# A fused adaLN transformer block on eight cores: a new order of the query/key and value projections on TensorE, of the copies to the scratch and of the gate and output weights

## The chip, the cores and the metric

The kernel runs on the eight NeuronCores of one Trainium2 chip, four on each of its two dies. Each core works on one half of the queries of one of four sequences: core 2b+s owns every second token of sequence b, starting at s. The cores exchange nothing. The time of a run is the device time of its slowest core in microseconds (us), and the time of a kernel is the median over its runs.

Names of the engines below: TensorE (PE), VectorE (DVE), ScalarE (ACT), GpSimd (POOL) and SyncE (SP, which only issues DMAs here).

## What is computed

The reference, cut to what matters (B=4, S=512, D=512, 16 heads of 32, 8 experts of F=512, low rank R=64 on the first two experts):

```python
mod = (silu(c) @ wmod).reshape(4, 6, 1, 512)          # six rows: sa, ca, ga, sb, cb, gb
ga, gb = sign(g) * maximum(abs(g), 0.25) for each     # the two gates
h = layernorm(x) * (1 + ca) + sa
q, k, v = split((h @ W_qkv.T + b_qkv).reshape(B, S, 16, 96), 3)
q, k = rope(q), rope(k)                               # cos/sin over the head's 32 columns
p = softmax(where(causal, -10000, q @ k.T * 32**-0.5))
x = x + ga * ((p @ v) @ W_out.T + b_out)
h = layernorm(x) * (1 + cb) + sb
w = router_weights(h @ Wr)                            # zone weights, or the top two where none is in the zone
gate, up = h @ Wg[e], h @ Wu[e]                       # + (h @ Ga) @ Gb, (h @ Ua) @ Ub for e < 2
mid = silu(gate) * up
out = sum_e w[e] * (mid @ Wd[e])                      # + (mid @ Da) @ Db for e < 2
x = x + gb * out
```

## The kernel before

Every engine's program is written out by hand, instruction after instruction, in `adaln_program`; semaphores alone order one engine against another. Each engine works its list strictly in order, so an instruction that waits holds up all behind it.

**Precision.** Products run as three float32r matmuls: each operand is a high part plus a low part, and `three` (L1114 to L1116) issues high times high, high times low and low times high. ACT makes the high part of a weight (`high`, L456), DVE or POOL the low part (`low`, L682 on DVE, L358 on POOL).

**Weights.** All weights and the modulation matrix come from HBM as pieces of 128x1024 floats (512 KB; those of the low-rank `ag` are half as wide), in the order of the list `SEQ`, into a ring of six raw buffers. `piece_in` (L293) issues piece i on SP once the piece six places ahead of it in `SEQ` has been used up: for a weight that is when its low part is made, for a modulation piece when DVE has summed it. A number k in `high(k)`/`low(k)` counts `WEIGHTS`: 0 is qk 0, 1 and 2 are the values' weight, 3 to 5 are qk 1 to 3, 6 and 7 the output projection (o 0, o 1), 8 and 9 the low-rank pieces ag 0 and ag 1, and 10 on are the experts' weights. `MODS` numbers the twelve half rows of the modulation: 0 to 3 shift and scale of the first norm, 4 to 7 of the second, 8 and 9 gate ga, 10 and 11 gate gb.

**Front part.** The projections of one group of four heads (`qk_tile(g)`, keys 128x512 and queries 128x256) and of one quarter of the tokens (`value_tile(t)`) share h, which lies transposed in SBUF. For each group, ACT adds the bias (`add_bias`, L471 and L472), DVE and POOL rotate (`rotate`, L729, L733, L736, and `times_cos`, L377), ACT writes the high part (`qk_high`, L478) and POOL the low part (`qk_low`, L383). SP writes both parts to a scratch in HBM (`stack_out`, L298) and reads them back with the heads of a group side by side (`stack_in`, L311, five DMAs), so that the three products of a score lie under each other in the contraction (the tile `stk`, 96 rows; for group 2 it lies in h's place, so `hx`).

**Modulation.** `scale_mod(m)` (ACT, L503) multiplies half of a piece by silu(c), `sum_mod(m)` (DVE, L765) adds the other half, `fold(m)` (POOL, L363) folds two parts, and PE sums over partitions with ones: `mod_columns` (L1127) for m < 8, `mod_row` (L1135) for the gates. ACT copies a gate from PSUM (L598) and DVE clips it (`gate`, L780 to L783). The output weights are multiplied by gate ga on POOL before they are split (`gate_projection`, L390).

**Attention.** For a group, `scores(g, n)` (six units, L1205 and L1207) gives the scores from which DVE takes the maxima (L746, L748); `split_maxima` and `max_transpose` (L1213) bring them into `stk` through ACT (`max_rows`, L493); `scores_t(g, n)` (L1231 to L1241) computes the transposed scores less the maximum, ACT takes exponentials (`exps`, L513), and `weighted` (L1266) multiplies by the values and by ones. DVE divides (`FINISH`, L793 to L810), ACT and DVE split the result (`o_high` L530, `o_low` L819). PE's list runs `scores_t(g)` and `scores(g+1)` in turn. `project` multiplies by the output weights.

**Behind attention.** The second norm (`residual` L930, statistics, `deviation` on ACT L522, normalisation L698, transposes L1424, `h2`) leads to the experts, whose gate, up and down products run one after another on PE. Two runs of dummy matmuls (`keep_busy`, L1148) fill PE's waits in the second norm. At the end `weigh(7)` (L856, L858) adds the last expert, and SP sends the two quarters of the output.

## Time and profile before

| | |
|---|---|
| median of the runs | 275.29 us (two runs: 275.03 and 275.54) |
| the profiled execution | 272.86 us |
| its span on the slowest core (core 1) | 271.2 us |
| spans of cores 0 to 7 | 266.9, 271.2, 267.0, 271.0, 268.0, 269.7, 269.6, 270.3 us |
| mean granted clock of the cores | 0.968 to 0.985 |
| PE busy | 234.4 us (86%) |
| DVE busy | 191.6 us (71%) |
| ACT busy | 140.8 us (52%) |
| POOL busy | 57.1 us (21%) |
| DMA | 49.90 MB, mean 184 GB/s |

The profile page is that of one execution, taken on its slowest core. All times within it count from the first instruction of that core. The profiled execution took 1.7 us more than its span, and 2.4 us less than the median of the runs. A granted clock of 1 is TensorE's full 2.4 GHz, 0.5 its lower level of 1.2 GHz; values between are means over a stretch. The chain of the page goes 68% through PE, 10% through DVE, 8% through DMA and 6% through ACT.

In a timeline row stand the start, the time from the first to the last instruction merged into the row, the engine, the line, the operation, the tiles (written <- read), the count, and in brackets the idle time ahead of it and what ended that.

### The profile page before, as it was taken

How to read it: one execution, taken by the hardware profiler on the slowest of the kernel's cores; microseconds unless marked ns; L12 is line 12 of the kernel's file. 1: busy time of each engine (PE TensorE's matmuls, PEld its weight loads, DVE VectorE, ACT ScalarE, POOL GpSimd, SP SyncE). 2: the span in 40 equal slices, each digit the busy share in tenths (PEclk: the TensorE clock that was granted, in tenths of full speed). 3: DMA queues.
4: the chain of work that ended last, by engine and by line, in shares of the span. 5: the costliest groups of instructions: out<-in, count | busy, mean ns of one | idle time of the engine just before them, and what ended most of it. 6: DMA issues, size and time to landing. Idle time of an engine off the chain costs nothing.

```text
span 271.2 us, 5318 instructions; the slowest of 8 cores (266.9 to 271.2 us)
## 1 busy us (share of the span) xinstructions
PE 234.4 (86%) x1756; PEld 207.0 (76%) x1756; DVE 191.6 (71%) x307; ACT 140.8 (52%) x235; POOL 57.1 (21%) x40
## 2 busy tenths in 40 slices
PE   0067889099989889889999999999999999999993
PEld 0065678068667667779998998998989989899982
DVE  1398999369879662788898758887779657772264
ACT  2276563317757877775885345645437454531200
POOL 5043826605456972400000000000000000000000
PEclk9995999869999999999999999999999999999999
DMA  5999677979978942408489548665843667000002
GB/s 130 229 322 301 234 196 216 226 275 265 253 214 219 361 172 80 139 19 243 147 245 347 205 137 301 187 211 190 277 156 118 228 187 248 0 0 2 0 2 77
DMA packets 16299, 49.90 MB, mean 184 GB/s; under 512 B 1808, under 2 KB 3088, under 8 KB 16272
## 3 DMA queue, kind: packets, MB, share of 16 engines
q1 hardware_dynamic: 16272, 49.55, 59.1%
q8 instruction: 15, 0.25, 0.4%
q14 instruction: 12, 0.10, 0.1%
HBM read 45.88 MB, written 3.67 MB: 183 GB/s over the span
## 4 chain that ended last, share of the span: by engine, by line
PE 68%; DVE 10%; DMA 8%; ACT 6%; issue 5%; SPq 1%; DVEq 0%; ACTq 0%
PE ps L1114 18%; PE ps L1116 18%; PE ps L1115 18%; DMA stk<-qk_scratch 3%; DVE w_lo L682 3%; DMA xv<-in_x 3%; PE ps L1205 2%; DMA qk_scratch<-qkh 2%; PE ps L1266 2%; PE ps L1207 1%; ACT w_hi L456 1%; DVE probs L765 1%; PE ps L1237 1%; PE ps L1302 1%; PE ps L1231 1%
## 5 line engine op out<-in xcount | busy, mean ns | idle before, releaser
L1114 PE MATMUL ps<-hx,w_hi 128*128 128x256 f32 (+1 forms) x280 | 79.8, 285 | 0.9 <-DVE w_lo L682 0.9
L1115 PE MATMUL ps<-hx,w_hi 128*128 128x256 f32 (+1 forms) x280 | 79.5, 284 | 0.0
L1116 PE MATMUL ps<-hx,w_lo 128*128 128x256 f32 (+1 forms) x280 | 79.5, 284 | 0.0
L682 DVE TENSOR_TENSOR w_lo<-raw,w_hi 128x1024 fp32r<-128x1024 f32 x55 | 68.7, 1291 | 8.4 <-ACT w_hi L456 8.0
L456 ACT ACTIVATE w_hi<-raw 128x1024 fp32r<-128x1024 f32 (+1 forms) x62 | 61.4, 1034 | 12.2 <-PE ps L1116 5.6
L1114 PEld LDWEIGHTS ps<-hx,w_hi 128*128 128x128 f32 x280 | 52.6, 188 | 2.3 <-issue 1.4
L1115 PEld LDWEIGHTS ps<-hx,w_hi 128*128 128x128 f32 x280 | 52.6, 188 | 0.9
L1116 PEld LDWEIGHTS ps<-hx,w_lo 128*128 128x128 f32 x280 | 52.6, 188 | 0.5
L554 ACT ACTIVATE stk<-probs 128x512 fp32r<-128x512 f32 x16 | 10.1, 631 | 44.9 <-DVE probs L835 44.9
L1116 PE MATMUL ps<-w_hi,stk 128*128 128x512 f32 x72 | 28.5, 396 | 0.0
L1115 PE MATMUL ps<-w_lo,stk 128*128 128x512 f32 x64 | 25.3, 396 | 0.0
L1114 PE MATMUL ps<-w_hi,stk 128*128 128x512 f32 x64 | 25.3, 395 | 0.0
L835 DVE TENSOR_TENSOR probs<-rope,ps 128x512 f32<-128x512 f32 x16 | 11.0, 687 | 15.5 <-PE ps L1116 11.3
L840 DVE TENSOR_TENSOR stk<-probs,stk 128x512 fp32r<-128x512 f32 x16 | 11.1, 692 | 10.6 <-ACT stk L554 10.4
L358 POOL TENSOR_TENSOR w_lo<-raw,w_hi 128x1024 fp32r<-128x1024 f32 (+1 forms) x7 | 14.9, 2147 | 10.0 <-ACT w_hi L456 10.0
L1205 PE MATMUL ps<-stk 96*128 96x512 f32 (+1 forms) x24 | 9.9, 459 | 7.7 <-DMA stk<-qk_scratch 7.7
L1116 PEld LDWEIGHTS ps<-w_hi,stk 128*128 128x128 f32 x72 | 13.5, 188 | 3.3
L1141 PE MATMUL ps<-tab,xv 128*128 128x128 f32 x16 | 3.3, 391 | 14.6 <-DVE xv L698 14.6
L746 DVE TENSOR_REDUCE mx<-ps 128x1 f32<-128x512 f32 x16 | 10.7, 685 | 7.3 <-PE ps L1207 7.1
L513 ACT ACTIVATE probs<-ps 128x448 f32<-128x448 f32 (+1 forms) x24 | 12.1, 525 | 5.9 <-PE ps L1241 3.5
L503 ACT ACTIVATE probs<-raw,scT 128x256 f32<-128x256 f32 x24 | 10.7, 502 | 8.3 <-DMA raw<-in_pieces 8.3
L1141 PEld LDWEIGHTS ps<-tab,xv 128*128 128x128 f32 x16 | 3.1, 214 | 14.6 <-issue 14.6
(205 smaller groups left out, 433.2 us busy)
## 6 DMA issues: line engine op xcount, KB each, us to landing
raw<-in_pieces SPq DMA_DIRECT2D x72, 512.0 KB, 4.7
qk_scratch<-qkh SPq DMA_DIRECT2D x8, 384.0 KB, 4.8
stk<-qk_scratch SPq DMA_DIRECT2D x6, 256.0 KB, 5.5
stk<-qk_scratch SPq DMA_DIRECT2D x3, 384.0 KB, 4.1
xv<-in_x SPq DMA_DIRECT2D x4, 256.0 KB, 5.6
trig<-in_trig SPq DMA_DIRECT2D x1, 768.0 KB, 8.8
stk<-qk_scratch SPq DMA_DIRECT2D x6, 128.0 KB, 5.8
hx<-qk_scratch SPq DMA_DIRECT2D x2, 256.0 KB, 6.3
```

Source lines behind the costliest of these rows:

```text
L358: nc.gpsimd.tensor_tensor(*split_low(pool, k)).then_inc(lo_pool, 1)
L456: nc.scalar.activation(w_hi[:, k % NSLOT, 0:width(k)], raw[:, PLACE[WEIGHTS[k]] % NRAW, 0:width(k)], ACT.Copy).then_inc(hi_done, 1)
L503: nc.scalar.activation(mod_sum[:, m % 4, h, :], w[:, 2 * h, :], ACT.Copy, scale=scT[:, 2 * h:2 * h + 1])\
L513: nc.scalar.activation(probs[:, (u // 3) % 2, u % 3, 0:seen], ps[:, BT + u % 2, 0:seen], ACT.Exp, scale=SCALE)\
L682: V.tensor_tensor(*split_low(dve, k)).then_inc(lo_dve, 1)
L746: last = V.tensor_reduce(mx[:, 1, j:j + 1], ps[:, BS + u, :], AX.X, ALU.max, negate=True)
L835: V.tensor_tensor(mid[:, n % 2, :], sg[:, n % 2, :], ps[:, BU + n % 2, :], ALU.mult).then_inc(mid_done, 1)
L840: V.tensor_tensor(mid_lo[:, e % 2, 2 * c:2 * c + 2, :].rearrange("p f q -> p (f q)"), mid[:, n % 2, :], mid_hi[:, e % 2, 2 * c:2 * c + 2, ...
L1114: mm(out_ap, l_hi, r_hi, start=start and n == 0, stop=False)
L1115: mm(out_ap, l_hi, r_lo, start=False, stop=False)
L1116: last = mm(out_ap, l_lo, r_hi, start=False, stop=stop and n == len(parts) - 1)
L1205: mm(ps[:, BS + u, c0:c0 + keys], stk_of(g)[0:KHL, j, S + t * P:S + (t + 1) * P], stk_of(g)[0:KHL, j, 0:keys], start=True, stop=False)
```

## The change

It has five parts.

1. **PE's list in the front part.** Before: qk 0, v 0, qk 1, v 1, qk 2, modulation 4 and 5, scores 0.0 to 0.2, v 2, scores 0.3 to 0.5, modulation 6 and 7, qk 3, transposed maxima, v 3, the four gate rows. Now: qk 0, v 0, v 1, qk 1, v 2, qk 2, modulation 4 and 5, scores 0.0 to 0.2, qk 3, scores 0.3 to 0.5, modulation 6 and 7, v 3 with the transposed maxima in its middle. ACT's, DVE's and POOL's lists follow; on DVE, `rotate(0)` stands ahead of `low(3)`, and `rotate(2)` ahead of all maxima of group 0. `rotate(3)` stands ahead of group 1's maxima in both lists.
2. **SP's list.** Piece 14 no longer stands ahead of the first copy to the scratch, pieces 15 to 17 no longer between the stacks of groups 0 and 1. Pieces 14 and 15 now follow the copy out of group 2, 16 and 17 follow its copy in, and 18 and 19 stand between the copy out and the copy in of group 3.
3. **`SEQ`.** The pieces of o 0, o 1, ag 0 and ag 1 now come ahead of the pieces of gate gb (modulation 10 and 11).
4. **The gates.** Their parts now lie in `gates` and `gpos` instead of in the modulation's buffer. Gate ga is summed by PE in group 1 of attention, and clipped after DVE's first finish; gate gb is summed between the last two chunks of the output projection. With gate ga, the gated output weights (`high(6)`, `high(7)`) go from ACT's group 1 to its group 2, `high(8)` and `high(9)` to group 3, and the first two projections of PE's group 3 to its last two units.
5. **The end.** The last expert's second token tile is computed in two halves of 256 columns, and so weighed and sent.

```diff
-SEQ = MODS[0:4] + WEIGHTS[0:6] + MODS[4:12] + WEIGHTS[6:]
+SEQ = MODS[0:4] + WEIGHTS[0:6] + MODS[4:10] + WEIGHTS[6:10] + MODS[10:12] + WEIGHTS[10:]
...
+        LAST_PARTS = [(0, slice(0, D)), (1, slice(0, D // 2)), (1, slice(D // 2, D))]
@@ SyncE @@
                 pieces_in(8, 14)
                 sp.dma_start(masks[:, :], dram["masks"]).then_inc(mask_in, 16)
-                pieces_in(14, 15)
                 stack(0)
-                pieces_in(15, 18)
-                stack(1)
+                for part in range(2):
+                    stack_out(1, part)
+                for part in range(2):
+                    stack_in(1, part)
                 for part in range(2):
                     stack_out(2, part)
-                pieces_in(18, 20)
+                pieces_in(14, 16)
                 for part in range(2):
                     stack_in(2, part)
+                pieces_in(16, 18)
                 for part in range(2):
                     stack_out(3, part)
+                pieces_in(18, 20)
                 for part in range(2):
                     stack_in(3, part)
                 pieces_in(20, 22)
@@ GpSimd, attention @@
+                fold(8)
+                fold(9)
                 gate_projection(0)
                 gate_projection(1)
                 pool.wait_ge(mx_lo_done, NG - 1)
                 low(6)
                 low(7)
...
                 pool.wait_ge(mx_lo_done, NG)
+                fold(10)
+                fold(11)
                 for k in range(8, NW):
                     if not ON_DVE[k]:
                         low(k)
@@ ScalarE, attention @@
                 exps(0, range(2, 6))
-                for g, pieces in ((1, (6, 7)), (2, (8, 9)), (3, (10,))):
+                scale_mod(8)
+                scale_mod(9)
+                for g, pieces in ((1, ()), (2, (6, 7)), (3, (8, 9, 10))):
                     max_rows(g)
-                    exps(g, range(6))
+                    exps(g, range(2))
+                    for n in range(2, 6):
+                        if g == 3:
+                            scale_mod(10 + (n - 2) // 2, [n % 2])
+                        exps(g, [n])
+                        if g == 1 and n == 2:
+                            copy_gate(0)
                     o_high(g - 1)
                     for k in pieces:
                         high(k)
                 table_of(ACT.Sqrt)
                 o_high(NG - 1)
                 for k in range(11, EARLY - 2):
                     high(k)
                 for t in range(NQ):
                     deviation(NT + t + 1, slice(t, t + 1))
                     if t == 0:
+                        copy_gate(1)
                         high(EARLY - 2)
@@ VectorE, front part and attention @@
                 low(2)
+                rotate(0)
                 low(3)
-                rotate(0)
...
-                maxima(0, range(0, 3))
                 rotate(2)
-                sum_mod(8)
-                sum_mod(9)
-                maxima(0, range(3, 6))
+                maxima(0)
                 split_maxima(0)
-                sum_mod(10)
-                sum_mod(11)
                 modulation(1)
                 rotate(3)
                 maxima(1)
                 split_maxima(1)
-                gate(0)
+                sum_mod(8)
+                sum_mod(9)
                 for g in range(NG):
                     for n, finish_step in enumerate(FINISH):
                         finish_step(g)
                         if g + 2 < NG:
                             maxima(g + 2, range(n, n + 1 if n < 3 else 6))
                     if g + 2 < NG:
                         split_maxima(g + 2)
+                    if g == 0:
+                        gate(0)
+                    if g == NG - 2:
+                        sum_mod(10)
+                        sum_mod(11)
                     o_low(g)
@@ TensorE @@
-                for g in range(3):
-                    qk_tile(g)
-                    if g == 2:
-                        pe.wait_ge(mask_in, 16)
-                        pe.wait_ge(mod_read, 1)
-                        mod_columns(4)
-                        mod_columns(5)
-                        for n in range(3):
-                            scores(0, n)
-                    value_tile(g)
+                qk_tile(0)
+                value_tile(0)
+                value_tile(1)
+                qk_tile(1)
+                value_tile(2)
+                qk_tile(2)
+                pe.wait_ge(mask_in, 16)
+                pe.wait_ge(mod_read, 1)
+                mod_columns(4)
+                mod_columns(5)
+                for n in range(3):
+                    scores(0, n)
+                qk_tile(3)
                 for n in range(3, 6):
                     scores(0, n)
                 mod_columns(6)
                 mod_columns(7)
-                qk_tile(3)
-                max_transpose(0)
-                value_tile(3)
-                for m in range(8, 12):
-                    mod_row(m)
+                value_tile(3, lambda: max_transpose(0))
 
                 for g in range(NG - 1):
                     for n in range(6):
                         scores_t(g, n)
                         scores(g + 1, n)
+                        if n == 1 and g == 1:
+                            mod_row(8)
+                            mod_row(9)
...
                 for n in range(6):
                     scores_t(NG - 1, n)
-                    if 1 <= n <= NQ:
-                        project(n - 1, [0])
+                    if n >= 4:
+                        project(n - 4, [0])
...
                 for t in range(NQ):
                     project(t, range(1, NC - 1))
+                mod_row(10)
+                mod_row(11)
                 for t in range(NQ):
                     project(t, [NC - 1]).then_inc(out_ready, 1)
                 for t, pause in enumerate((10, 7)):
                     keep_busy(BV, pause)
+                    if t:
+                        pe.wait_ge(gate_copied, 2)
```

SP's list around the first two stacks, before (L293 is a piece, L298 a copy out, L311 the five DMAs of a copy in):

```order
L329 DMA masks<-in_masks 128x640
L293 DMA raw<-in_pieces 128x1024
L298 DMA qk_scratch<-qkh 128x768 x2
L311 DMA stk<-qk_scratch 32x4x768
L311 DMA stk<-qk_scratch 32x4x256
L311 DMA stk<-qk_scratch 32x4x512 x2
L311 DMA stk<-qk_scratch 32x4x256
L293 DMA raw<-in_pieces 128x1024 x3
L298 DMA qk_scratch<-qkh 128x768 x2
```

and the same place of the changed kernel (L301, L306 and L319 are the same three lines there):

```order
L337 DMA masks<-in_masks 128x640
L306 DMA qk_scratch<-qkh 128x768 x2
L319 DMA stk<-qk_scratch 32x4x768
L319 DMA stk<-qk_scratch 32x4x256
L319 DMA stk<-qk_scratch 32x4x512 x2
L319 DMA stk<-qk_scratch 32x4x256
L306 DMA qk_scratch<-qkh 128x768 x2
```

The piece ahead of the first copy out and the three pieces behind the first copy in are gone from here.

DVE's list around the first rotation, before (L682 is the low part of a weight, L729 to L736 the rotation, L765 a modulation sum):

```order
L682 TENSOR_TENSOR w_lo<-raw,w_hi 128x1024 x2
L729 STREAM_SHUFFLE rope<-rope 128x768
L733 TENSOR_TENSOR rope<-rope,trig 128x768
L736 TENSOR_TENSOR rope<-rope 128x768
L682 TENSOR_TENSOR w_lo<-raw,w_hi 128x1024 x2
L765 SCALAR_TENSOR_TENSOR probs<-raw,scT,probs 128x256 x4
```

and now (L701, L748 to L755 and L784):

```order
L701 TENSOR_TENSOR w_lo<-raw,w_hi 128x1024
L748 STREAM_SHUFFLE rope<-rope 128x768
L752 TENSOR_TENSOR rope<-rope,trig 128x768
L755 TENSOR_TENSOR rope<-rope 128x768
L701 TENSOR_TENSOR w_lo<-raw,w_hi 128x1024 x3
L784 SCALAR_TENSOR_TENSOR probs<-raw,scT,probs 128x256 x4
```

One low part, that of qk 1's weight, has gone from ahead of the rotation to behind it.

ACT's list from the end of the exponentials of group 3 to the first deviation of the second norm, before (L456 is the high part of a weight, L518 a table load, L530 `o_high`, L522 the deviation):

```order
L513 ACTIVATE probs<-ps 128x384
L530 ACTIVATE hx<-ht,tab 128x256
L456 ACTIVATE w_hi<-raw 128x1024
L518 ACTIVATE spare<-eps 128x1
L530 ACTIVATE hx<-ht,tab 128x128 x2
L456 ACTIVATE w_hi<-raw 128x1024 x3
L522 ACTIVATE sd<-mv,eps 128x1
```

and now:

```order
L516 ACTIVATE gates<-raw,scT 128x256
L530 ACTIVATE probs<-ps 128x384
L547 ACTIVATE hx<-ht,tab 128x256
L467 ACTIVATE w_hi<-raw 128x512 x2
L467 ACTIVATE w_hi<-raw 128x1024
L535 ACTIVATE spare<-eps 128x1
L547 ACTIVATE hx<-ht,tab 128x128 x2
L467 ACTIVATE w_hi<-raw 128x1024 x3
L539 ACTIVATE sd<-mv,eps 128x1
```

The two narrow high parts (ag 0 and ag 1) have come here from one group earlier, and a modulation half now stands ahead of each of the last four exponentials; the three high parts ahead of the deviation stand where they stood.

## Rows read from the trace of the kernel before

**Rows 1.** Windows of core 1; columns: busy us (count) PE, PEld, DVE, ACT, POOL, granted clock, DMA share, GB/s.

```profile
48.00:55.00 7.00, 0.21 (x1) 0.24 (x1) 2.02 (x5) 2.58 (x5) 5.17 (x4) 0.76 0.98 241
55.00:59.00 4.00, 4.00 (x14) 2.82 (x15) 2.88 (x5) 0.91 (x2) 0.00 (x0) 0.57 0.88 353
```

**Rows 2.** Timeline of PE, core 1, front part.

```profile
34.88 0.48 PE L1114 MATMUL ps<-hx,w_hi 128*128 128x512 f32 x1 [0.95 <-DVE w_lo L682]
...
46.16 0.95 PE L1127 MATMUL ps<-ones,probs 128*128 128x1 f32 x8
54.79 0.77 PE L1205 MATMUL ps<-stk 96*128 96x512 f32 x1 [7.68 <-DMA stk<-qk_scratch]
...
66.87 0.48 PE L1114 MATMUL ps<-w_hi,hx 128*128 128x512 f32 x1
...
69.73 1.02 PE L1135 MATMUL ps<-probs,ones 128*128 128x256 f32 x4
...
73.24 0.35 PE L1231 MATMUL ps<-stk 112*128 112x256 f32 x1 [0.25 <-ACT gates L598]
```

**Rows 3.** Timeline of SP, core 1: pieces, copies out, copies in.

```profile
39.06 0.33 SPq L293 DMA_DIRECT2D raw<-in_pieces  x1
39.48 2.76 SPq L298 DMA_DIRECT2D qk_scratch<-qkh  x2
44.48 2.21 SPq L311 DMA_DIRECT2D stk<-qk_scratch  x5
46.79 1.89 SPq L293 DMA_DIRECT2D raw<-in_pieces  x3
...
59.24 2.21 SPq L311 DMA_DIRECT2D stk<-qk_scratch  x5
```

**Rows 4.** Chain of waits, core 1, stretch 30 to 82: start, us.

```profile
46.27 8.39 DMA stk<-qk_scratch
```

**Rows 5.** Timeline of PE, core 0, its first scores.

```profile
49.92 0.77 PE L1205 MATMUL ps<-stk 96*128 96x512 f32 x1 [5.47 <-DMA stk<-qk_scratch]
```

**Rows 6.** Timeline of SP, core 0, the first copy in.

```profile
42.28 2.22 SPq L311 DMA_DIRECT2D stk<-qk_scratch  x5
```

**Rows 7.** DMAs of the tile qk_scratch, core 1: issue to landing.

```profile
DMA to landing us min/median/max: 2.6/5.3/9.7
```

**Rows 8.** DMAs of L293 (pieces), core 1, stretch 60 to 135.

```profile
DMA to landing us min/median/max: 3.2/4.0/8.6
```

**Rows 9.** Timeline of DVE, core 1.

```profile
36.89 0.96 DVE L736 TENSOR_TENSOR rope<-rope 128x768 f32<-128x768 f32 x1 [0.17 <-DVE rope L733]
...
44.85 2.45 DVE L733 TENSOR_TENSOR rope<-rope,trig 128x768 f32<-128x768 f32 x1
...
81.38 0.69 DVE L783 SCALAR_TENSOR_TENSOR gates<-gpos,gates 128x512 f32<-128x512 f32 x1
...
88.14 0.48 DVE L819 SCALAR_TENSOR_TENSOR stk<-ht,tab,hx 128x256 fp32r<-128x256 f32 x1
```

**Rows 10.** Timeline of DVE, core 1, the end.

```profile
268.12 0.69 DVE L858 TENSOR_TENSOR trig<-trig,ht 128x512 f32<-128x512 f32 x1
```

**Rows 11.** Timeline of ACT, core 1, attention to second norm.

```profile
87.31 1.99 ACT L456 ACTIVATE w_hi<-raw 128x1024 fp32r<-128x1024 f32 x2
...
98.11 2.13 ACT L493 ACTIVATE stk<-ps,of_head 16x128 fp32r<-16x128 f32 x8 [0.55 <-PE ps L1213]
...
112.86 0.29 ACT L522 ACTIVATE sd<-mv,eps 128x1 f32<-128x1 f32 x1 [0.46 <-DVE mv L690]
```

**Rows 12.** Timeline of POOL, core 1, attention.

```profile
88.49 4.70 POOL L358 TENSOR_TENSOR w_lo<-raw,w_hi 128x1024 fp32r<-128x1024 f32 x2 [1.56 <-ACT w_hi L456]
...
94.65 2.51 POOL L441 TENSOR_TENSOR trig<-trig 128x512 f32<-128x512 f32 x2 [0.20 <-POOL trig L437]
97.67 2.61 POOL L358 TENSOR_TENSOR w_lo<-raw,w_hi 128x512 fp32r<-128x512 f32 x2 [0.51 <-ACT w_hi L456]
```

**Rows 13.** Groups of instructions, core 1: count, busy us, mean ns, idle before.

```profile
L363 POOL TENSOR_TENSOR probs<-probs 128x256 f32<-128x256 f32 x10 | 9.1, 913 | 22.4 <-DVE probs L765 22.4
```

90 lines of the change are left out of this document (49 added, 41 removed).

## The prediction

> **What bounds the kernel now.** I read the windows first. TensorE is busy nearly throughout, except early: between 48 and 55 us it works 0.21 us, while the DMA engines are 98% busy, and its granted clock falls; between 55 and 59 the mean is 0.57, so for most of these 4 us it stands at 1.2 GHz [rows 1]. PE's timeline shows what it is: PE ends the modulation columns at 47.11, waits 7.68 for the stack of group 0, and begins the scores at 54.79 [rows 2]. The chain of waits goes through that stack's last DMA, 8.39 us long [rows 4]. SP's timeline shows what stands ahead of it: the first copy out comes at 39.48, right behind a piece for which SP waited until 39.06, though the rotation had ended at 37.85 [rows 3, 9]; the copy in is issued at 44.48, and three pieces follow it. Behind this, PE is the bound, with short waits in attention and in the second norm. From the experts on it never waits for more than a moment, so whatever is saved ahead of them and not given back ahead of them is saved at the end. Neither front nor attention changes the number of matmuls of the projections: the gain can only be waits.
>
> **The change part by part.** I follow one point, the second transposed score unit of group 0, which starts at 73.24 before [rows 2].
>
> *Value tile 1 beside the wait for qk 1's weight.* PE waited 0.95 there [rows 2]; now v 1 lies in it: -0.95.
>
> *The stack of group 0.* The rotation loses one low part ahead of it. Its multiplication by sine now meets POOL's multiplication by cosine; such a meeting made it 2.45 us long where the sum takes 0.96 [rows 9]. I count the rotation 2.3 us earlier, at 35.5, and the high part at 36.4. But SP has piece 13 ahead of the copy, and that needs the low part of qk 1, which is now behind the rotation, near 36.7; with the masks the copy out goes at 37.6, 1.9 earlier than before. The copy in was issued 5.0 after the copy out [rows 3], so now at 42.6. On core 1 PE could start 10.3 us after the copy in was issued, on core 0 7.64 [rows 3, 2, 5, 6]; both had three pieces behind. Nothing follows now until the next copy out, so I lean to the short end and take 8.4: the stack is in at 51.0. PE gets there at 47.11 - 0.95 + 2.86 (v 2 now stands ahead; a value tile lasts from 66.87 to 69.73 [rows 2]) = 49.0, and waits 2.0 instead of 7.68: -5.6. Ends: at 7.6 the wait is 1.2, at 10.3 it is 3.9.
>
> *The clock.* 4 us at 0.57 cost 1.7 us of work against full rate [rows 1]. After a wait of 2 us I expect no fall: -1.7, with 0 as the other end.
>
> *The gate rows.* Between the end of v 3 and the point lie 3.5 us: four gate rows, two copies [rows 2]. Now the maxima are transposed halfway through v 3, ACT's eight small copies take 2.13 [rows 11] and v 3's own copy follows, so the point comes 1.6 after v 3: -1.9.
>
> Together the point comes 10.2 us earlier, at 63.0. The rest is what is given back.
>
> *Gate ga in groups 1 and 2.* Two gate rows take PE 1.02 [rows 2] in group 1; about 0.4 of it falls into waits for exponentials: +0.6. ACT's row maxima of group 2 no longer stand behind 1.99 of high parts [rows 11]: -0.4. In group 1 DVE sums instead of clipping, which is shorter; but the clipping, near 2.5 us up to 82.07 [rows 9], now lies ahead of group 1's finish and group 3's maxima. DVE had about 1.5 us of slack there, and later the high parts stand ahead of the maxima's copies where ACT had 0.55 to spare [rows 11]: +0.5, between 0 and 1.5. Modulation 8 and 9 on ACT lie in its wait for the maxima: nothing, or 0.5 if that wait is gone.
>
> *The stack of group 3.* Its copy out (64.3) now has group 2's copy in and two pieces ahead of it, and two narrow pieces follow. A copy out took between 2.6 and 9.7 us to land [rows 7]; the long one had a stack and three pieces ahead. I take 8.5, then some 8 us for the copy in: landed at 81.1, where PE wants it at 80.8: +0.3. Ends: with 4.6 it is early by 4, with 9.7 and 8.39 it is late by 3.9.
>
> *Group 3 of PE.* Two projections of 0.7 each (three of a value tile's twelve matmuls [rows 2]) filled waits in units 1 and 2; in units 4 and 5 they fill only half: +0.75, between 0 and 1.4. The four modulation halves on ACT lie in its waits for scores but for 0.1.
>
> *Gate gb.* Its two rows (1.02) stand ahead of the last chunk; PE waited there for the split of the last heads, so half is hidden: +0.5. The copy of this gate on ACT lies in a later wait.
>
> *The high parts ahead of the deviation.* This is the dearest new wait. `high(12)` and `high(13)` stand ahead of the deviation (112.86 [rows 11]); their raw pieces reuse the buffers of ag 0 and ag 1, so they are issued when POOL has made those low parts. Before, POOL was through with them at 100.28 [rows 12]. Now, in the clock of before: POOL begins the output weights' low parts at 97.5, when ACT has made the first high part in the place of the narrow ones that ended at 97.56 [rows 11]; from there to the end of the biases it took 8.7 (88.49 to 97.16 [rows 12]); two folds at 0.9 [rows 13] and the low parts of ag (2.61 [rows 12]) end at 110.6. A piece lands 4.0 later (3.2 to 8.6 [rows 8]), and its high part takes 1.0: the deviation can come at 115.4, where PE and DVE would want it at 112.86 + 0.75 + 0.5 = 114.1. So +1.3, between 0 and 3.5.
>
> *The end.* Two operations of 0.75 and 0.69 behind the last matmul [rows 10] become half as wide; a half-width one takes 0.48 [rows 9]: -0.6.
>
> Sum: -10.2 + 0.6 - 0.4 + 0.5 + 0.3 + 0.75 + 0.5 + 1.3 - 0.6 = -7.25. Against the profiled execution (272.86) that is 265.6; the median of the runs stands 2.4 above it, and I carry that over: 275.29 - 7.25 = **268.0 us**.
>
> **The rivals.**
>
> *A, group 0's stack takes as long as before (11%).* The pieces behind it were not what made it slow, as its own short packets and the other cores' traffic are; core 1 then again needs 10.3 us. For it: all eight cores copy at once, and DMA is 98% busy; against: core 0 needed only 7.64 with the same queue. PE waits 3.9 and the clock falls as before: +1.9 + 1.7, so 271.6. The Trainium skill (DMA: Bandwidth & Descriptors, "Queues, rings and completion order") states that each DMA engine consumes descriptors in ring order, so pieces queued behind a stack would not delay it. By that rule alone this is the case to expect, with 271.6 instead of 268.0.
>
> *B, the stack of group 3 is late (11%).* Its queue now carries what was taken from ahead of groups 0 and 1. At the long end above PE waits 3.9 instead of 0.3: 271.6.
>
> *C, the wait ahead of the deviation is at its long end (9%).* A piece needs about 6 us instead of 4 to land: +2.2, 270.2.
>
> *D, the new waits are hidden (17%).* POOL is faster, the projections fill gaps as before: without the 0.75, the 1.3 and the 0.3 it is 265.7.
>
> *E, POOL's queue becomes the bound (5%), the case on the other side.* From gate ga's clipping on POOL has in one row two gatings, two low parts, three biases, two folds and two low parts, some 17 us, and the experts' first weights wait for each. If VectorE holds it up as in the meeting above, it ends later still. PE's gate rows of gb and the deviation both wait for it. Each us later costs one: from 7.25 us beyond my 110.6 on the kernel is slower than before, from 12.8 by over 2%. At 8 us the time is 276.0. Against: in group 3 DVE has only one finish to do, and no row of before shows POOL held up for long there.
>
> That the last rotation goes ahead of group 1's maxima changes nothing on DVE, where it stood so; what moves it is PE's earlier qk 3. Should the whole front part only shift its wait, it would be case A.
>
> **How the numbers follow.** The forecast has 47%, with a range of its own of 265.9 to 269.7. The range over cases takes in D below and A to C above: 264.8 to 272.0. Faster by over 2% means below 269.8: forecast and D, 0.64. Within 2%: A, B, C and half of E, 0.33. Slower: 0.03. Two per cent is about what a measurement of this kernel can tell from no change.
>
> **What would show it.** In PE's timeline the wait at the first scores is near 2 us, the windows behind it show a clock of 1, and the point above stands near 63. The wait for qk 1's weight is gone. The first copy out goes at 37.6, the copy in lands 8.4 after issue. In group 2 PE waits for the stack by less than 1 us. ACT's high parts ahead of the deviation wait for their pieces, the last by about 1 us. The first expert matmul comes 6.7 earlier than before. Wrong would be a stack still 10 us long, a PE wait of over 2 us in group 2, or a deviation later than 108, where I expect 106.2.

## The result and the profile after

The changed kernel takes **277.42 us** (median of 11 runs, 276.45 to 279.67) against 275.02 of the kernel before in the same job (10 runs): the ratio is 1.0115, 95% interval 1.0081 to 1.015. It is slower, by less than 2%. The forecast was 268.0 with 264.8 to 272.0. The profiled execution took 277.97, with spans of 271.4 to 276.4.

I begin where the prediction did, on core 1. Timeline of PE after the change (start, us, line, operation, count, [wait and what ended it]):

```profile
49.01 0.47 PE L1236 MATMUL ps<-stk 96*128 96x512 f32 x1 [0.29 <-DMA stk<-qk_scratch]
...
63.26 0.35 PE L1262 MATMUL ps<-stk 112*128 112x256 f32 x1 [1.07 <-ACT xv L494]
...
84.30 0.77 PE L1236 MATMUL ps<-stk 96*128 96x512 f32 x1 [3.08 <-DMA stk<-qk_scratch]
...
110.59 0.47 PE L1140 MATMUL ps<-w_hi,hx 128*128 128x512 f32 x1 [1.50 <-DVE stk L838]
112.96 0.47 PE L1140 MATMUL ps<-w_hi,hx 128*128 128x512 f32 x1 [1.44 <-DVE stk L838]
```

The first scores come at 49.01 after a wait of 0.29 instead of 7.68, and the point that the prediction followed at 63.26 instead of 73.24 [rows 2]. The front part gained 9.98 us. Then a wait of 3.08 for group 3's stack and two at the last chunk of the output projection are new. Windows of the same core (columns as in [rows 1]):

```profile
48.00:55.00 7.00, 6.34 (x39) 5.18 (x38) 4.93 (x7) 2.93 (x5) 5.65 (x4) 1.00 0.76 220
55.00:59.00 4.00, 3.79 (x21) 2.92 (x22) 3.90 (x7) 1.40 (x3) 3.34 (x2) 1.00 0.91 267
80.00:84.00 4.00, 1.22 (x31) 0.93 (x23) 2.00 (x5) 2.28 (x8) 2.40 (x1) 0.88 0.99 253
84.00:88.00 4.00, 3.70 (x16) 2.98 (x16) 2.13 (x5) 0.87 (x2) 2.36 (x2) 0.50 0.88 346
88.00:96.00 8.00, 8.00 (x60) 5.53 (x62) 5.05 (x8) 4.32 (x8) 1.71 (x1) 0.50 0.02 4
```

The granted clock now stays at 1.00 from 48 to 59, where it had fallen to 0.76 and 0.57 [rows 1]. The fall has moved: behind the wait for stack 3, PE is busy for 12 us at half the clock.

A balance by stretches, from PE's timelines of all cores. "Group 1" lasts from the point to the first transposed score unit of group 1, the next two rows from there to the first such unit of group 2 and of group 3, and the last stretch from that of group 3 to the first expert matmul.

| core 1 | before | after | difference |
|---|---|---|---|
| to the point | 73.24 | 63.26 | -9.98 |
| group 1 | 8.04 | 8.38 | +0.34 |
| group 2 until its scores | 8.80 | 9.03 | +0.23 |
| the next, with the scores of group 3 | 9.11 | 16.70 | +7.59 |
| last stretch | 20.07 | 24.29 | +4.22 |
| first expert matmul at | 119.26 | 121.66 | +2.40 |

Below I call the fourth row the **stretch of stack 3** and the fifth the **last stretch**. Over the eight cores the stretch of stack 3 went from 9.1 to 10.1 us up to 14.3 to 16.7 on six cores; the other two (9.5) lost 4 us one group earlier, at a wait of 2.0 to 2.2 for group 2's stack. The last stretch went from 20.0 to 20.1 up to 24.2 to 25.9 on all eight. Nothing is given back behind it: experts and end take 151.7 us on core 1 against 151.9.

What stands around the two losses, core 1 after the change, timeline of SP, then of DVE, then of POOL:

```profile
64.25 0.91 SPq L301 DMA_DIRECT2D raw<-in_pieces  x2
65.36 2.35 SPq L306 DMA_DIRECT2D qk_scratch<-qkh  x2
67.80 1.35 SPq L301 DMA_DIRECT2D raw<-in_pieces  x2
75.08 2.95 SPq L319 DMA_DIRECT2D stk<-qk_scratch  x5
```

```profile
102.09 2.40 DVE L784 SCALAR_TENSOR_TENSOR gates<-raw,scT,gates 128x256 f32<-128x256 f32 x2
107.97 4.85 DVE L838 SCALAR_TENSOR_TENSOR stk<-ht,tab,hx 128x128 fp32r<-128x128 f32 x2 [0.40 <-ACT hx L547]
```

```profile
105.43 7.23 POOL L369 TENSOR_TENSOR w_lo<-raw,w_hi 128x512 fp32r<-128x512 f32 x4
```

The copy out of stack 3 stands between four pieces, and the copy in is issued 9.7 us behind it, at 75.08; the scores that wait for it begin 9.2 later. And two instructions of 128x128 on DVE take 4.85 us beside POOL's four low parts. The same places before, core 1, timeline of SP, of DVE and of PE:

```profile
75.33 2.36 SPq L298 DMA_DIRECT2D qk_scratch<-qkh  x2
80.04 2.70 SPq L311 DMA_DIRECT2D stk<-qk_scratch  x5
```

```profile
109.36 0.65 DVE L819 SCALAR_TENSOR_TENSOR stk<-ht,tab,hx 128x128 fp32r<-128x128 f32 x2 [0.40 <-ACT hx L530]
```

```profile
109.86 0.48 PE L1114 MATMUL ps<-w_hi,hx 128*128 128x512 f32 x1 [0.25 <-DVE stk L819]
```

There the copy in was issued 4.7 us behind the copy out, the two DVE instructions took 0.65 with POOL idle, and PE waited 0.25 at the last chunk. On core 1 the whole 4.22 of the last stretch lies ahead of the dummy matmuls of the second norm: from their start to the first expert matmul it is 7.92 us in both kernels.

### The profile page after: what moved, and what is told of

Its sections match the earlier page's. It is cut to its first block, busy times and chain, and to the rows that moved or that the text cites. A ratio compares the mean times of both kernels' runs of the same rounds, so it can differ in the third digit from the quotient of the medians.

```text
span 276.4 us, 5351 instructions; the slowest of 8 cores (271.4 to 276.4 us)
## 1 busy us (share of the span) xinstructions
PE 241.1 (87%) x1768; PEld 213.0 (77%) x1768; DVE 198.4 (72%) x309; ACT 140.8 (51%) x235; POOL 57.8 (21%) x40
## 4 chain that ended last, share of the span: by engine, by line
PE 63%; DMA 14%; DVE 8%; issue 6%; SPq 4%; ACT 4%; DVEq 0%; ACTq 0%
PE ps L1140 17%; PE ps L1141 17%; PE ps L1142 17%; DMA qk_scratch<-qkh 5%; DMA raw<-in_pieces 5%; DMA stk<-qk_scratch 4%; SPq L319 2%; DVE w_lo L701 2%; PE ps L1236 2%; PE ps L1297 2%; SPq L301 2%; ACT stk L504 1%; PE ps L1177 1%; PE ps L1238 1%; DVE stk L838 1%
## 5 line engine op out<-in xcount | busy, mean ns | idle before, releaser
L701 DVE TENSOR_TENSOR w_lo<-raw,w_hi 128x1024 fp32r<-128x1024 f32 x55 | 68.2, 1280 | 9.2 <-ACT w_hi L467 8.8
L1140 PEld LDWEIGHTS ps<-hx,w_hi 128*128 128x128 f32 x280 | 53.2, 190 | 1.6 <-issue 0.6
L1141 PEld LDWEIGHTS ps<-hx,w_hi 128*128 128x128 f32 x280 | 53.2, 190 | 1.0
L571 ACT ACTIVATE stk<-probs 128x512 fp32r<-128x512 f32 x16 | 10.1, 632 | 45.0 <-DVE probs L854 45.0
L1142 PE MATMUL ps<-w_hi,stk 128*128 128x512 f32 (+1 forms) x76 | 29.4, 386 | 0.0
L1141 PE MATMUL ps<-w_lo,stk 128*128 128x512 f32 (+1 forms) x68 | 26.0, 382 | 0.0
L1140 PE MATMUL ps<-w_hi,stk 128*128 128x512 f32 (+1 forms) x68 | 26.0, 382 | 0.0
L765 DVE TENSOR_REDUCE mx<-ps 128x1 f32<-128x512 f32 x16 | 10.8, 687 | 9.2 <-PE ps L1238 9.2
L530 ACT ACTIVATE probs<-ps 128x448 f32<-128x448 f32 (+1 forms) x24 | 12.3, 525 | 9.7 <-PE ps L1264 5.3
L1142 PEld LDWEIGHTS ps<-w_hi,stk 128*128 128x128 f32 x76 | 14.4, 189 | 3.1
L1236 PE MATMUL ps<-stk 96*128 96x512 f32 (+1 forms) x24 | 11.4, 521 | 5.3 <-DMA stk<-qk_scratch 5.3
L1140 PEld LDWEIGHTS ps<-w_hi,stk 128*128 128x128 f32 x68 | 12.8, 188 | 2.5
L1141 PEld LDWEIGHTS ps<-w_lo,stk 128*128 128x128 f32 x68 | 12.8, 188 | 2.4
```

The lines of the kernel that those rows point to most:

```text
L530: nc.scalar.activation(probs[:, (u // 3) % 2, u % 3, 0:seen], ps[:, BT + u % 2, 0:seen], ACT.Exp, scale=SCALE)\
L571: nc.scalar.activation(mid_hi[:, e % 2, 2 * c:2 * c + 2, :].rearrange("p f q -> p (f q)"), mid[:, n % 2, :], ACT.Copy).then_inc(mid_hi_don ...
L701: V.tensor_tensor(*split_low(dve, k)).then_inc(lo_dve, 1)
L765: last = V.tensor_reduce(mx[:, 1, j:j + 1], ps[:, BS + u, :], AX.X, ALU.max, negate=True)
L1140: mm(out_ap, l_hi, r_hi, start=start and n == 0, stop=False)
L1141: mm(out_ap, l_hi, r_lo, start=False, stop=False)
```

## The experiments

All are built on the changed kernel. Ratios are to the kernel before, in the same job.

**First set.** The stack alone, the clock alone, and the meeting of DVE and POOL.

`x1_stack3`:
```
+ stack_out(3); stack_in(3)          # behind stack_in(2)
+ pieces_in(16, 22)                  # all behind it
```


> Pieces 16 to 19 go on SyncE's queue behind group 3's copy in instead of around its copy out. Theory (the late stack costs both its wait and the clock behind it): the copy out, which lands 9.7 us after its issue in the changed kernel on core 1, lands in about 5; the copy in is issued at about 71 instead of 75.1, the PE wait of 3.08 us at 84.30 goes below 0.5, the granted clock of 84 to 96 us rises from 0.50 to 1.00, and group 2 takes 9 to 10 us instead of 16.7 on core 1: the kernel takes 270 to 272.5 us instead of 277.4. Rival (group 2 is slow for another reason, such as the work that the ScalarE and VectorE have beside it): the wait goes and the group stays at 13 us or more, 274 to 275. Rival (the gain is handed back further on, since the gate's rows and the high parts then meet the same GpSimd work): group 2 is short but the stretch from group 3's first scores to the first expert matmul is longer than its present 24.3 us on core 1, 274 to 277.

**272.16 us, 0.9891 (0.984 to 0.9941).** The wait for stack 3 is gone on five cores and 0.6 to 0.8 on three, and the stretch of stack 3 takes 8.7 to 9.4 on every core. Timeline of SP and window, core 1:

```profile
65.50 1.84 SPq L306 DMA_DIRECT2D qk_scratch<-qkh  x2
71.35 2.21 SPq L319 DMA_DIRECT2D stk<-qk_scratch  x5
```

```profile
84.00:88.00 4.00, 3.50 (x61) 2.56 (x64) 3.05 (x8) 3.49 (x6) 3.02 (x2) 1.00 1.01 316
```

The copy in follows the copy out by 5.9 us instead of 9.7, and the clock stays. This is the theory, and gives 5.3 us by the medians, 6.2 by the ratios; the last stretch keeps its 24.7 to 25.6, which is the second rival's half of the matter.

`x2_clock`, on TensorE:
```
  scores_t(g, n)
+ if g == 2 and n == 0: keep_busy(BQ, 12)
  scores(g + 1, n)
```


> Twelve small matmuls whose result nobody reads are put on TensorE ahead of group 3's first scores, so that it is at work while it waits for stack 3; stack 3 comes as late as before. Theory (wait 3.1 us, clock 4.5 us of the 7.6 that group 2 grew by): the first scores of group 3 start where they did (84.3 on core 1), the granted clock behind them is 0.9 or more, and group 2 takes 12 to 13 us instead of 16.7: 272.5 to 274.5 us. Rival (the clock falls for another reason than the wait ahead of it, or costs nothing since other engines set the pace there): the group's length stays above 15.5 us, 276.5 to 278.

**276.73 us, 1.0019 (0.9974 to 1.0065).** The total lies in the rival's range; the cores tell the two apart. Timeline of PE and window, core 0, then core 1 of the same run:

```profile
79.89 2.90 PE L1177 MATMUL ps<-tab 128*128 128x128 f32 x24
83.49 0.47 PE L1236 MATMUL ps<-stk 96*128 96x512 f32 x1 [0.70 <-DMA stk<-qk_scratch]
```

```profile
86.00:90.00 4.00, 3.56 (x52) 2.67 (x50) 3.79 (x10) 3.20 (x6) 0.02 (x1) 1.00 0.20 74
```

```profile
86.79 0.47 PE L1236 MATMUL ps<-stk 96*128 96x512 f32 x1 [1.52 <-DMA stk<-qk_scratch]
```

```profile
92.00:96.00 4.00, 4.00 (x36) 2.87 (x38) 2.14 (x5) 2.81 (x5) 0.51 (x1) 0.50 0.00 0
```

On core 0 the small matmuls fill 2.90 us and 0.70 is left: the clock holds, and the stretch takes 12.1, which is the 9.1 of before and 3.0 of lateness. On core 1 the stack is later and 1.52 is left: the clock falls to 0.50 and the stretch takes 16.9. The other cores show that the length of what is left does not decide by itself. Core 3:

```profile
87.49 0.47 PE L1236 MATMUL ps<-stk 96*128 96x512 f32 x1 [2.02 <-DMA stk<-qk_scratch]
```

```profile
88.00:92.00 4.00, 4.00 (x36) 3.34 (x35) 3.71 (x9) 2.27 (x5) 0.00 (x0) 1.00 0.55 213
```

Here 2.02 is left and the clock holds. It holds on six cores, with 0.32 to 2.02 left, and falls on two, with 1.42 and 1.52. Without the small matmuls it fell in the changed kernel on all six cores that waited 1.68 to 3.60, and in `x3_guard`, below, on the five that waited 3.50 to 4.05 but not behind 2.20 and 2.72. So the clock hangs on the wait, and work in the wait keeps it on most cores, not on all: of core 1's 7.6 us some 3 are the wait and the rest the clock. How long a wait may be is not shown.

`x3_guard`, on GpSimd, and `x4_both`, which has this and the queue order of `x1_stack3`:
```
+ pool.wait_ge(o_lo_done, NG + 1)
  for k in range(8, NW): ...
```


> GpSimd's four low parts ahead of the expert stages wait for the last low part of the attention output on VectorE (one wait on a constant, before the first of them). Theory (VectorE's two 128x128 instructions took 4.85 us on core 1 instead of 0.65 because GpSimd's low parts ran beside them, and the TensorE waits of 1.50 and 1.44 us and the low clock behind come from that): the two take 0.6 to 0.8 us, the two waits go below 0.5 us each, and the stretch from group 3's first scores to the first expert matmul falls from 24.3 to 21 to 22.5 us on core 1: 274.5 to 276 us; GpSimd ends 3 to 4 us later but before the first matmul that needs it. Rival (the chain of pieces, high parts and deviation sets that stretch): the two instructions are short and the first expert matmul comes no earlier, 277 to 278. Rival on the other side: GpSimd's delayed parts are now late for the first expert stage, 278 to 280.

> The queue order of the first kernel of this set and the GpSimd wait of the third together. Theory: both gains add, 6 us from group 2 and 2 to 3 us ahead of the expert stages: 267 to 270 us, so 0.97 to 0.98 of the kernel before the change. Rival (they overlap, as with stack 3 in time the two meet less or the pieces for the expert stages come too late): 270 to 272.

**283.57 us, 1.0305 (1.0237 to 1.0372), and 278.97, 1.0138 (1.0056 to 1.0219).** Both are misses: the wait makes either kernel 5 to 7 us slower. Core 1 of `x3_guard`, timeline of DVE:

```profile
107.81 0.64 DVE L839 SCALAR_TENSOR_TENSOR stk<-ht,tab,hx 128x128 fp32r<-128x128 f32 x2 [0.40 <-ACT hx L548]
...
117.10 0.16 DVE L714 RECIPROCAL rstd<-sd 128x1 f32<-128x1 f32 x1 [4.85 <-ACT sd L540]
```

The two instructions are back at 0.64, so the meeting was what stretched them. But DVE then waits 4.85 us for ACT's deviation. ACT stands at high parts 12 and 13, whose pieces go into the raw buffers of `low(8)` and `low(9)`, as its timeline on the same core shows:

```profile
113.50 1.06 ACT L468 ACTIVATE w_hi<-raw 128x1024 fp32r<-128x1024 f32 x1 [4.55 <-DMA raw<-in_pieces]
```

POOL's delay has gone through the queue to the deviation.

**Second set**, all with the early stack. `y1_guard10` puts the wait ahead of `low(10)`; `y3_rows` takes the scaling and the sums of rows 10 and 11 one group earlier; `y2_guard_rows` has both; `y4_pieces` puts pieces 14 and 15 behind the copy in of stack 0.
```
+ if k == 10: pool.wait_ge(o_lo_done, NG + 1)                   # y1, y2
- if g == 3: scale_mod(10 + (n - 2) // 2, [n % 2])              # y2, y3: ScalarE
+ if g == 2: scale_mod(10 + (n - 2) // 2, [n % 2])
- if g == NG - 2: sum_mod(10); sum_mod(11)                      # y2, y3: VectorE
+ if g == NG - 3: sum_mod(10); sum_mod(11)
+ pieces_in(14, 16)                                             # y4: behind stack(0)
```


> The kernel with group 3's stack ahead of pieces 16 to 19 (272.2 us in the set before), and GpSimd's wait for VectorE's last low part of the attention output stands ahead of the third of its four low parts only, so that the two whose raw buffers the pieces of the expert stages wait for are not held up. Theory (VectorE and GpSimd exclude each other where both read and write the on-chip memory; the wait ahead of all four failed since it delayed the buffers, the pieces, the high parts and behind them the deviation): the two 128x128 instructions at 101.57 us of core 1 take 0.65 to 0.8 us instead of 3.87, and the first expert matmul comes 1 to 3 us earlier (114.28 on core 1 before): 269.5 to 271.5 us. Rival (the pieces for the high parts ahead of the deviation set the time anyway): the two are short and the first expert matmul comes within 0.7 us of where it was: 271.5 to 273.

> As the kernel before in this set, and the scaling and the sums of modulation rows 10 and 11 one head group earlier: ScalarE's four among the exponentials of group 2, VectorE's four behind the maxima of group 3. Theory (in group 3 these eight instructions hold up the exponentials and the output of group 2: from the first scores of group 3 to VectorE's transposed sums 10.3 us on core 1 against 7.6 before the change): group 3 gains 1.5 to 2.5 us of that, group 2 loses 0 to 1: 268 to 270.5 us. Rival (group 2 and group 3 are loaded alike, what one gains the other loses): within 0.7 us of the kernel with the wait alone.

> Group 3's stack early, and the rows 10 and 11 one head group earlier, without the GpSimd wait. Theory: group 3 gains 1.5 to 2.5 us as in the kernel before in this set, and the meeting of VectorE and GpSimd at the last low parts stays or grows, since VectorE comes to it earlier: 270 to 272 us. Rival: no gain, 272 to 273.

> Group 3's stack early, and the two pieces 14 and 15 back right behind the copy in of stack 0 (they stood behind the copy out of stack 2). Theory (what is queued behind a copy takes its share of the DMA engines and lengthens it, the largest term of the prediction): the copy in of stack 0 lands 1 to 3 us later than the 7.1 to 8.2 us of the changed kernel, the wait ahead of the first scores is 2 to 5 us on most cores instead of 0.3 to 2.9, with the clock at 0.5 behind it: 273.5 to 276 us. Rival (the engines serve a queue in its order, so what stands behind delays nothing; the gain in front came from the copy out and in being issued earlier): copy in within 0.5 us of before, kernel within 0.7 us of 272.2.

`y1_guard10`: **273.25, 0.9881 (0.9839 to 0.9923)**, no different from `x1_stack3`. The two instructions take 0.64 to 1.04 on every core, and PE no longer waits for them, yet the last stretch is 24.1 to 27.2: that meeting alone was not what held it. Five cores still wait 1.4 to 3.9 for the normalised rows, and on three the stretch of stack 3 takes 11.9 to 12.9. Core 1, timelines of POOL, DVE and PE:

```profile
86.80 4.67 POOL L367 TENSOR_TENSOR w_lo<-raw,w_hi 128x1024 fp32r<-128x1024 f32 x2
```

```profile
86.98 2.19 DVE L775 TENSOR_TENSOR mx_rows<-mx,mx_rows 128x8 fp32r<-128x8 f32 x1
```

```profile
89.43 0.43 PE L1244 MATMUL ps<-tab,mx_rows 128*112 128x128 f32 x1 [3.17 <-DVE mx_rows L775]
```

A subtraction of 8 columns, 0.17 us where nothing meets it, takes 2.19: it was issued 0.18 behind POOL's instruction of 2.3 us and ends with it. The Trainium skill (SBUF — State Buffer, "SBUF: two separate sides") states that a VectorE operation with two inputs in SBUF and a GpSimd operation that reads it share one port pair as an exclusive lock, so that the later one stands still until the first has ended; the 2.19 agrees. So do the 4.85 above: the first of the two instructions ends with POOL's third low part and the second with its fourth, each within some 0.2 us.

`y2_guard_rows` and `y3_rows`: **280.3, 1.0138 (1.0085 to 1.0191) and 279.67, 1.0123 (1.0078 to 1.0167)**. The first is a miss for a reason that none of the theories had, and the second likewise: piece 20 is not there yet. ACT waits 3.6 to 5.1 for it on the eight cores of `y3_rows`, among the exponentials of group 2. Core 0:

```profile
87.08 0.51 ACT L514 ACTIVATE gpos<-raw,scT 128x256 f32<-128x256 f32 x1 [4.83 <-DMA raw<-in_pieces]
```

`y4_pieces`: **273.82, 0.9912 (0.9877 to 0.9948)**. From the issue of the copy in of stack 0 to the first scores it took 7.12 to 8.46 us in `x1_stack3` (mean of eight cores 7.8, in `y1_guard10` 7.6) and 8.17 to 10.20 here (9.1). Two pieces of 512 KB behind a copy cost it 1.3 us or more. The total only leans the same way, since the intervals overlap.

**Third set.** `z1_guards` adds `mx_lo_done, NG` ahead of `low(6)` to `y1_guard10`; `z3_hold` also waits for stack 3 ahead of piece 18; `z5_order` also puts ACT's `high(12)`, `high(13)` behind the two deviations and `high(14)` behind the modulation; `z7_noguard10` is that without the wait ahead of `low(10)`.
```
- pool.wait_ge(mx_lo_done, NG - 1)                              # ahead of low(6)
+ pool.wait_ge(mx_lo_done, NG)
- pieces_in(16, 22)                                             # z3 on
+ pieces_in(16, 18); sp.wait_ge(stk_in[3], 16 * 5); pieces_in(18, 22)
- high(12), high(13); deviation; copy_gate(1); high(14); deviation        # z5 on
+ deviation; copy_gate(1); high(12); deviation; high(13); modulation; high(14)
```


> Group 3's stack early and GpSimd's wait ahead of the third of its four low parts, as in the second set; in addition GpSimd's first low part (output weights) waits for the split of group 3's row maxima instead of group 2's. Theory (where this split comes while GpSimd is at a low part, VectorE's 128x8 subtraction of 0.17 us takes 2.2 us, TensorE waits 3.2 us for the maxima's transpose and its clock falls: so on three cores of the run in the second set, with group 2 at 11.9 to 12.9 us instead of 8.8): group 2 takes 8.7 to 9.5 us on every core; the rest as before: 270 to 272.5 us. Rival (the long groups come from the stacks or from something else): one core or more still has a group 2 over 11 us.

> As the kernel before in this set, and pieces 18 to 21 are issued only when group 3's stack has landed, with pieces 16 and 17 directly behind the stack. Theory (what is queued behind a copy shares the DMA engines with it): the stack lands 1 to 2 us sooner and so do pieces 16 and 17, GpSimd's gate projection starts when the gate is done (0 to 1.5 us sooner on the cores where it waited for the piece), no PE wait for stack 3 over 0.3 us, pieces 18 to 21 land before they are wanted: 0 to 1 us faster than the kernel before. Rival: the later pieces are late for ScalarE's rows 10 and 11 (a ScalarE wait for a piece ahead of the first of them), 1 to 3 us slower.

> As the kernel before in this set, and ScalarE's high parts 12 and 13 behind the two deviations instead of ahead of the first, high part 14 behind the second modulation. Theory (GpSimd's low parts free the raw buffers 3 to 5 us later in the changed kernel's own time than before the change, so the pieces for the high parts come late, and the first deviation stands behind them in ScalarE's order: 3.9 us of PE wait at the normalised rows on core 0 of the second set's kernel): the deviation follows its moments at once, the PE wait for the normalised rows is below 0.5 us on every core, and the stretch from group 3's first scores to the first expert matmul falls from 24.1 to 27.2 us to 21.5 to 23: 267.5 to 270 us. Rival (the high parts are only moved from one wait to another: the first expert stage then waits for low parts 12 and 13 on VectorE): 270 to 272.5.

> As the kernel before in this set, without GpSimd's wait ahead of its third low part. Theory: VectorE's two last low parts of the attention output take 3 to 4 us again and TensorE waits 1.4 us for them, so 1.5 to 3 us slower than with the wait. Rival (the meeting with GpSimd costs nothing on the path, or the wait costs as much): within 0.7 us of the kernel with the wait.

On this chip the experts ran at a lower clock in every kernel (284.52 for the kernel before), so the totals of **284.14, 283.02, 281.17 and 281.51** are not compared; the stretches ahead of the experts are. `z1_guards`: one core still has 13.2 us, and its stack was 2.12 late; no maxima wait is long. `z5_order`: no PE wait for the normalised rows over 0.6 on any core, against 1.2 to 5.7 on all eight in `z3_hold`: the order on ACT, not the number of pieces, decides that wait. In its place the wait for the modulated rows, ahead of the first expert matmul, grows from 0.55 to 1.38. The last stretch is 22.4 to 25.6 (mean 24.1, against 25.7 in `z3_hold`). PE's wait for the normalised rows on core 0, `z3_hold`, then `z5_order`:

```profile
113.82 1.11 PE L1463 MATMUL ps<-tab,rope 128*128 128x128 f32 x4 [5.68 <-DVE rope L719]
```

```profile
109.90 0.86 PE L1465 MATMUL ps<-tab,rope 128*128 128x128 f32 x4 [0.58 <-DVE rope L721]
```

The held pieces show nothing clear. Without the wait ahead of `low(10)` five cores wait 1.3 to 1.4 at the last chunk, and the last stretch is 23.5 to 25.8 (mean 24.9 against 24.1): 0.8 us, less than expected, and small beside the spread of the cores.

**Fourth set.** `w3_order` is `z5_order` again on another chip; `w2_rows` moves the scaling of rows 10 and 11 behind group 3's exponentials in `x1_stack3`; `w1_all` is both.
```
- if g == 3: scale_mod(10 + (n - 2) // 2, [n % 2])              # among the exponentials
+ if g == 3: scale_mod(10); scale_mod(11)                       # behind o_high(2)
- if g == NG - 2: sum_mod(10); sum_mod(11)                      # ahead of o_low(g)
+ if g == NG - 2: sum_mod(10); sum_mod(11)                      # behind o_low(g)
```


> The kernel with group 3's stack early (0.989 of the kernel before), and the scaling of rows 10 and 11 behind group 3's exponentials and the high part of group 2's output, VectorE's sums of them behind the low part of group 2's output. Theory (a: four activations of 0.5 us among the exponentials hold TensorE 1.06 and 0.56 us and drop its clock for 4 us): no PE wait over 0.5 us among group 3's transposed scores, clock 1.00 there, and from group 3's first scores to VectorE's transposed sums of group 3 8 to 9 us instead of 10.3; the first expert matmul 1 to 2.5 us earlier relative to group 3's start: 0.980 to 0.987 of the kernel before. Rival (what those four instructions take is only moved behind, where VectorE and GpSimd wait for them): 0.987 to 0.995.

> The kernel with the stack early, GpSimd's two waits, pieces 18 to 21 behind the landing of the stack, and ScalarE's high parts 12 and 13 behind the deviations; rows 10 and 11 stay among the exponentials. Theory (b and c matter): from group 3's first scores to the first expert matmul 22.4 to 24 us instead of 24.7 to 25.6, 0.979 to 0.987 of the kernel before. Rival (b and c are hidden or moved on): 0.987 to 0.993.

> Both together: rows behind the exponentials, and the GpSimd waits, the held pieces and ScalarE's order. Theory: the gains add, from group 3's first scores to the first expert matmul 21 to 22.5 us (20.1 before the change): 0.970 to 0.980 of the kernel before. Rival (one of the three hides the others): no faster than the better of the two, 0.980 to 0.987.

`w3_order`: **270.49, 0.9816 (0.974 to 0.9892)**. `w2_rows`: **273.88, 0.9976 (0.9935 to 1.0017)**, `w1_all`: **272.35, 0.9895 (0.9827 to 0.9963)**: moving the rows gains nothing, and PE waits as before at group 3's transposed scores, 1.07 and 0.56. My cause (a) falls. `w3_order` holds the better clue. Its last stretch has two values, 22.4 us on cores 1 and 3 and 23.9 to 25.5 on the others, at the same two waits. Timeline of PE and window of core 3, then of core 2:

```profile
93.39 0.30 PE L1272 MATMUL ps<-stk 112*128 112x128 f32 x1 [1.06 <-ACT probs L532]
95.02 0.36 PE L1266 MATMUL ps<-stk 112*128 112x256 f32 x1 [0.57 <-ACT probs L532]
```

```profile
94.00:98.00 4.00, 3.43 (x32) 2.59 (x34) 3.22 (x4) 3.82 (x10) 3.61 (x4) 1.00 0.78 251
```

```profile
91.08 0.30 PE L1272 MATMUL ps<-stk 112*128 112x128 f32 x1 [1.07 <-ACT probs L532]
92.71 0.55 PE L1266 MATMUL ps<-stk 112*128 112x256 f32 x1 [0.56 <-ACT probs L532]
```

```profile
92.00:96.00 4.00, 3.44 (x15) 3.00 (x15) 3.65 (x4) 2.62 (x6) 3.80 (x4) 0.57 0.68 207
```

One program, the same waits to 0.01 us, and the clock stays on one core and falls on the other: 3.0 us between the two last stretches. On cores 5 and 7 it is at 1.2 GHz for 3.4 us, on the other four that fall for 6.8.

**Fifth set.** `v1_one_high` takes one of the two high parts from ahead of the copies of group 3's maxima, `v3_max_first` both, on `w1_all`. GpSimd's order follows: low 6, biases, low 7 in the first, biases, low 6, low 7 in the second, where the two transfers that the biases need also go ahead of pieces 18 to 21.
```
- for g, pieces in (... (2, (6, 7)), ...)
+ for g, pieces in (... (2, (6,)), ...)      # v1; (2, ()) in v3, high(6) behind exps(3, range(2))
+ if g == 3 and n == 2: high(7)
```


> The last set's kernel with everything together (0.9895 of the kernel before), and of the two high parts of the output weights only the first stands ahead of the copies of group 3's row maxima, the second behind group 3's third exponential; GpSimd's biases stand between their two low parts. Theory (the copies stand 1 us later in ScalarE's order than before the change, and the exponentials behind them hold TensorE): waits of 0.15 and 0.5 us at most at group 3's transposed scores instead of 1.07 and 0.56, clock 1.00 there, 2 to 3 us less from group 3's first scores to the first expert matmul (21.5 to 23 instead of 23.3 to 25.5): 0.975 to 0.985. Rival (the second low part of the output weights is now late for TensorE's projection): the waits go and one of over 1 us comes at the projection of chunk 2, 0.985 to 0.99.

> As the kernel before in this set, with both high parts behind the first exponentials of group 3 (one behind the second, one behind the third), GpSimd's biases ahead of both low parts, and their two transfers ahead of pieces 18 to 21. Theory: no wait at group 3's first transposed scores and clock 1.00; the first low part of the output weights is done 5 us later than in the kernel with two ahead, and TensorE's first projection (behind group 3's fifth transposed score) waits 0 to 1.5 us for it: 0.972 to 0.985. Rival (that wait is longer than 1.5 us and the clock falls behind it): 0.985 to 0.995.

**272.47, 0.9945 (0.99 to 0.999), and 273.5, 0.9953 (0.991 to 0.9996).** Both miss: the waits are 0.89 and 0.56 in the first and 0.89 and 0.94 in the second, the clock falls, and new waits for POOL's low parts come (1.6 to 3.0 on three cores of the first, 1.2 to 1.5 on all of the second). With the copies 0.5 us early, as before the change, the wait was still 0.7 longer than before it. So I laid the two PE timelines side by side. Before the change, core 0, what stood ahead of the same unit:

```profile
95.55 0.48 PE L1114 MATMUL ps<-w_hi,hx 128*128 128x512 f32 x1
95.86 0.39 PE L1115 MATMUL ps<-w_lo,hx 128*128 128x512 f32 x1
96.09 0.40 PE L1116 MATMUL ps<-w_hi,stk 128*128 128x512 f32 x1
96.64 0.30 PE L1237 MATMUL ps<-stk 112*128 112x128 f32 x1 [0.15 <-ACT probs L513]
```

The projection of chunk 0 stood there, and the change moved it to behind units 4 and 5.

**The last run**, on `w3_order`.
```
- if n >= 4: project(n - 4, [0])
+ if 1 <= n <= NQ: project(n - 1, [0])
```


> The kernel of the third and fourth set with the early stack, GpSimd's two waits, the held pieces and ScalarE's order (0.982 of the kernel before), and the two projections of chunk 0 back behind the transposed scores 1 and 2 of group 3, where they stood before the change. Theory (without them TensorE has two waits of 1.07 and 0.56 us there, and on six of eight cores its clock then falls to 1.2 GHz for 4 to 8 us: from group 3's first scores to the first expert matmul 25.4 us on those, 22.4 on the two whose clock stays): the waits become 0.15 to 0.4 and 0.5 us, the clock stays at 2.4 GHz on every core, the stretch is 21.5 to 23 us on every core: 0.970 to 0.979 of the kernel before. Rival (the first projection now waits for GpSimd's first low part of the output weights, 0.5 to 1.5 us, and the clock falls as before): 0.979 to 0.987, with stretches over 24.5 us on several cores.

**271.21 us, 0.9862 (0.9804 to 0.992).** The first wait is 0.21 to 0.25 on five cores, the clock behind it 1.00 on every core whose stack 3 was in time, and the last stretch 22.4 on five cores, 21.3 to 23.9 on the others. Core 5, PE's timeline and window:

```profile
90.48 0.30 PE L1272 MATMUL ps<-stk 112*128 112x128 f32 x1 [0.25 <-ACT probs L532]
```

```profile
90.00:94.00 4.00, 3.29 (x30) 2.63 (x31) 3.02 (x3) 3.77 (x9) 3.80 (x3) 1.00 0.85 159
```

The mechanism is as the theory has it; the total is not, and is no different from `w3_order` by the intervals. The slowest core decides, and in the profiled execution that is core 3, where a wait of 1.90 for stack 3 was followed by 10 us at clock 0.50 (14.5 us for the stretch), at a span of 271.1 where core 5 has 262.8. Both `w3_order` and `f1_fill` beat the kernel before and the changed one.

## Why the prediction was wrong

- **The front part** was right in its mechanism and, on core 1, in its size by luck: first copy out 37.20 (forecast 37.6), copy in to scores 7.4 (8.4), point at 63.26 (63.0), -9.98 of -10.2. Two errors cancel. The scores began at 49.01 instead of 51.0, since PE waited 0.29 and not 2.0. From there to the point it took 14.25 instead of 12.0, with waits of 0.58 for the maxima, 0.38 for their split and 1.07 ahead of the point. The clock held at 0.29, which does not test "after a wait of 2 us I expect no fall". The cores that waited so long speak against that sentence: behind 2.51 on core 0 and 2.15 on core 6 the clock fell, for 7 and for 3 us, while behind 1.66 on core 7 it held. On core 0 the point came at 67.77.
- **Rival A** falls. Copy in to scores took a mean of 7.6 over the cores, 8.7 before, and 9.1 against 7.8 with and without pieces behind. What the prediction drew from the ring order that the Trainium skill states (DMA: Bandwidth & Descriptors, "Queues, rings and completion order"), that pieces behind would not delay a copy, is not borne out by these rows. It concerned a part of the gain only: the copy out, 2.3 us earlier on core 1, is the other.
- **Gate ga in groups 1 and 2, +0.7,** was right: 0.57 on core 1.
- **The stack of group 3, +0.3, is the step that failed.** The forecast had a copy out issued at 64.3 and taking 8.5, and a copy in of 8 landing at 81.1 (these figures add up to 80.8), where PE wants it at 80.8. It was issued at 65.36, the copy out took 9.7, the copy in 9.2, and PE, which wanted it at 81.2, waited 3.08 on core 1 and 1.7 to 3.6 on six of eight: rival B, which had 11%. But rival B was mis-sized too. Its long end, 9.7 and 8.39 from 64.3, comes to 82.4, which is 1.6 late and not the 3.9 it states, so that its wait was near the measured one by luck. And it counts nothing for the clock, though the front part's terms had priced just that. Measured +7.6 on core 1, and 5 to 6 us of the total (`x1_stack3`).
- **Group 3 of PE, +0.75, failed in kind.** The two projections had covered ACT's exponentials. Without them the waits grew from 0.15 and 0.48 to 1.06 and 0.56 on most cores, which costs next to nothing where the clock stays (22.4 in `w3_order` as in `f1_fill`), and up to 3.0 us where it falls. On core 1 of the changed kernel they were 0.51 and 0.56 and the clock stayed, so there the term was some 0.4.
- **Gate gb and o_low, +0.5, were short of a meeting.** DVE's sums took 2.48 and 2.40 where those of gate ga took 0.88 and 1.35, and the last two low parts 4.85 instead of 0.65, beside POOL. The prediction knew such a meeting in the front part [rows 9] and in rival E, and left it out of this term. PE waited 1.50 and 1.44 where it had waited 0.25: with the gate's rows the term was 3.7 on core 1.
- **The high parts ahead of the deviation, +1.3:** on core 1 the deviation came at 114.6 (forecast 106.2, and "later than 108" was named as wrong), but mainly since all ahead of it was late; there its own last wait was for the moments. On cores 0, 2, 3, 4 and 6 ACT was still at the high parts, and PE waited 2.0 and 2.4 for the rows on cores 3 and 6. `z5_order` against `z3_hold` shows the wait: 1.2 to 5.7 us, gone with ACT's order, for 1.7 us of the last stretch on the mean.
- **POOL's queue (rival E)** was the right engine with the wrong price. POOL does not end late by itself, but its start hangs on gate ga and did not move with the front part: gate projection at 82.22 before and 81.60 after, while group 3 begins 1.8 us earlier on core 1 and, with stack 3 in time (`x1_stack3`), 10.5 earlier. What was idle time around DVE's low parts is now an overlap. Timeline of POOL, core 1, before and after:

```profile
82.22 4.71 POOL L390 TENSOR_TENSOR raw<-raw,gates 128x1024 f32<-128x1024 f32 x2 [3.02 <-DVE gates L783]
81.60 4.76 POOL L401 TENSOR_TENSOR raw<-raw,gates 128x1024 f32<-128x1024 f32 x2 [9.12 <-DVE gates L802]
```

- **The end, -0.6:** 0.2 on core 1.

What stays open: why the same waits take the clock on one core and not on another, and how much of the last 2.4 us of `f1_fill`'s last stretch (22.4 against 20.1) is the 1.38 us wait for the modulated rows, which its order on ACT brings, and how much the sums beside POOL.

## What to carry to other kernels

When a front part is pulled in, lay the old and the new timeline side by side and ask of every queue which of its items moved with it and which is held by something else; here POOL and the last stack did not move, and what had been apart met. Price a wait of PE with the clock behind it: a term of 0.75 was up to 3, a term of 0.3 was 7.6. Matmuls between waits may be worth more than their own time: before moving a filler, look at what it fills.

## What the runs showed of the hardware

- Waits of 1.06 and 0.56 us, 1.6 us apart, were followed by 3.4 to 6.8 us at 1.2 GHz on six of eight cores of `w3_order`, and by none on two. Behind 2.90 us of small matmuls, waits of 0.32 to 1.11 and one of 2.02 were not, two of 1.42 and 1.52 were (`x2_clock`).
- A DVE instruction with both inputs in SBUF that is issued while POOL is at one ends with it: 0.17 us became 2.19, two of 0.33 became 4.85. Instructions that read PSUM kept their time beside POOL (0.45 for a transpose, 0.69 for a reduction).
- Two pieces of 512 KB queued behind a copy in lengthened the time from its issue to the first scores by 1.3 us (7.8 to 9.1, mean of eight cores).
